# Two graph networks on one core: GpSimd instead of VectorE multiplies the adjacency with the triangle masks

## The chip, the cores and the metric

The kernel runs on one core of a Trainium2 chip. A core has five engines that work side by side, each through its own instructions in order: TensorE (PE in the profile, with PEld for its weight loads), VectorE (DVE), ScalarE (ACT), GpSimd (POOL) and SyncE (SP), which here only starts DMA transfers. They meet through semaphores: an instruction may wait until a counter has a value, and may raise one when it is done. The metric is the time of the whole program in microseconds (us). Before the change it is 1738.62 us, the median of three runs (1738.58 to 1738.7).

## The reference, cut to what matters

64 graphs of 128 nodes with 384 features go through two small graph networks of two layers each, with a residual around each network. The change touches the second network alone. For one graph and one layer it computes:

```
m_left  = h @ W_left.T ;  m_right = h @ W_right.T
u_left  = h @ m_left.T / sqrt(384) ;  u_right = h @ m_right.T / sqrt(384)
u = u_left * (triangle of adj with its diagonal) + u_right * (upper triangle of adj, transposed)
e = exp(u) * adj
ctx = (e / sum(e)) @ (h @ W_lin.T + b_lin)
h = relu(layer_norm(ctx))
...
out = x + h        # after the second layer
```

The two masked adjacencies (one for each of the two score matrices) depend on the graph's adjacency alone, not on the features. The kernel calls them the sides.

## The kernel before, in words

The second network works on groups of two graphs (G = 2). Four groups are a flight, so the 64 graphs are 8 flights (`iters` = 8). A group's pass through one layer is a turn: turns 0 to 3 are the four groups in layer one, turns 4 to 7 the same groups in layer two, turn 8 is turn 0 of the next flight. Two turns make a pair, and each engine's program is written out by hand as a list of steps, one for each pair. Step 0 runs once; then a loop runs 7 times over the steps 1, 2, 3 and 4; the last flight ends with the steps 1, 2 and 3. Step 4 is the first step of the next flight, so turns 8 to 11 stand for turns 0 to 3 of that flight. While a pair is in its attention part, TensorE already makes the weight products of the pair behind it. All matmuls are split into a high and a low part of the numbers (names with `_hi` and `_lo`), three passes each.

What one turn asks of VectorE, in its order: `mask_scores` multiplies the scores in PSUM with the sides (line 1524, result `uT`), `add_sides` adds the two halves (line 1528), `linear_low` (line 1512), `mask_exp` multiplies the exponential with the transposed adjacency (line 1532, result `dT`), and `linear_bias` takes the linear product out of PSUM (line 1506, result `lin`). TensorE's next `linear` product waits for that last one (`lin_out`), since there is one PSUM buffer, `ps_lin`, for it.

In the first layer `mask_scores` waits for the sides (`sides_done`). They are kept in four buffers, one for each group of a flight, and serve both layers. `make_sides` makes them in two instructions (line 1457): transposed adjacency times one mask, and adjacency times the other, 128 partitions by 256 elements each. VectorE does this in the middle of step 1 (turn 3), of step 2 (turn 8), of step 4 (turn 9) and at the end of step 4 (turn 10). SyncE loads the adjacency into two buffers (`adj_in`) that are free once the sides are made.

GpSimd has little to do in this network: a power for each normalisation (`sigma`, line 1365, and `x_power`, line 1361), and in steps 2 and 3 the residual work of layer two, `res_scale` (line 1372) and `res_shift` (line 1379), two instructions of 128 by 384 for each turn. They write `x_out`, which has two buffers, so `res_scale` of turn 7 waits until the result of turn 5 has been stored (`out_stored`). That store is issued by SyncE after VectorE's `residual` of turn 5 (line 1489), which stands at the end of step 3.

Of the kernel before, what the change touches and what calls it, by code (L numbers as in the profile page):

```python
# [7 lines left out]
P = 128  # L8
S = 128
D = 384  # L10
KT = D // P
G = 2
# [12 lines left out]
ALU = mybir.AluOpType  # L25
# [83 lines left out]
def in_flight(it, q, per_group, n):  # L109

    return it * (FLIGHT * per_group) + (q * per_group + n)


def loads_of(it, q):

    return 16 * (FLIGHT // 2) * it + 16 * (q // 2 + 1)


def flight_of(j):

    return j // TURNS * FLIGHT + j % FLIGHT
# [747 lines left out]
def network_two(nc, sems, shared, one, x1, adj, adj_t, weights, out):  # L869
# [16 lines left out]
    with ExitStack() as ctx:  # L886
# [95 lines left out]
        def sync(sp):  # L982
            def group(tensor_g, i, q):
                return tensor_g[bass.ds(i * FLIGHT + q, 1)].rearrange("a p b d -> (a p) b d")

            def load_x(i, q):
                sp.dma_start(x_in[q % 2][:], group(x_g, i, q)).then_inc(x_loaded[q % 2], 16)

            def load_res(i, q):
                sp.dma_start(x_res[q % 2][:], group(x_g, i, q)).then_inc(res_loaded[q % 2], 16)  # L990

            def load_adj(i, q):
                sp.dma_start(adj_in[q % 2][:], group(adj_g, i, q)).then_inc(adj_loaded[q % 2], 16)

            def load_adjT(i, q):
                sp.dma_start(adjT[q][:], group(adj_t_g, i, q)).then_inc(adjT_loaded[q], 16)

            def store_out(i, q):
                sp.wait_ge(sum_ready, in_flight(i, q, G, G))
                sp.dma_start(group(out_g, i, q), x_out[q % 2][:]).then_inc(out_stored[q % 2], 16)  # L1000

            def turn(it, more):

                sp.wait_ge(sides_done, in_flight(it, 2, 2, 2))
                load_adj(it + 1, 0)
                sp.wait_ge(sides_done, in_flight(it, 3, 2, 2))
                load_adj(it + 1, 1)
                sp.wait_ge(dT_ready, after_turn(it, 4, 1, 1))
                load_adjT(it + 1, 0)
                sp.wait_ge(sides_done, in_flight(it, 4, 2, 2))  # L1010
                load_adj(it + 1, 2)
                sp.wait_ge(dT_ready, after_turn(it, 5, 1, 1))
                load_adjT(it + 1, 1)
                sp.wait_ge(o_ready, after_turn(it, 8, 1, 1))
                load_x(it + 1, 2)
                sp.wait_ge(o_ready, after_turn(it, 9, 1, 1))
                load_x(it + 1, 3)
                sp.wait_ge(dT_ready, after_turn(it, 6, 1, 1))
                load_adjT(it + 1, 2)
                store_out(it, 0)  # L1020
                load_res(it, 2)
                sp.wait_ge(dT_ready, after_turn(it, 7, 1, 1))
                load_adjT(it + 1, 3)
                if more:
                    sp.wait_ge(o_ready, after_turn(it, 10, 1, 1))
                    load_x(it + 2, 0)
                    sp.wait_ge(o_ready, after_turn(it, 11, 1, 1))
                    load_x(it + 2, 1)
                store_out(it, 1)
                load_res(it, 3)  # L1030
                sp.wait_ge(sides_done, in_flight(it, 5, 2, 2))
                load_adj(it + 1, 3)
                store_out(it, 2)
                load_res(it + 1, 0)
                store_out(it, 3)
                load_res(it + 1, 1)

            for q in range(FLIGHT):
                load_adjT(0, q)
            for t in range(2):  # L1040

                sp.wait_ge(first.x_loaded[t], 16 * (ones + 1))
                sp.sem_inc(x_loaded[t], 16)
                sp.wait_ge(first.o_ready, after(ones - 1, 4 + t, 1, 1))
                sp.wait_ge(shared.x1_stored[t], 48)
                load_x(0, 2 + t)
                sp.wait_ge(first.adj_loaded[t], 16 * (ones + 1))
                sp.sem_inc(adj_loaded[t], 16)
            sp.wait_ge(first.x1_ready, after_group(ones - 1, 0, G, G))
            sp.dma_start(x_g[x_g.shape[0] - 2], x_out[0][:]).then_inc(shared.x1_stored[0], 16)  # L1050
            load_res(0, 0)
            sp.wait_ge(sides_done, 2)
            load_adj(0, 2)
            for t in range(2):
                sp.wait_ge(o_ready, 2 + t + 1)
                load_x(1, t)
            sp.wait_ge(sides_done, 4)
            load_adj(0, 3)
            sp.wait_ge(last_summed, G)
            load_res(0, 1)  # L1060
            sp.dma_start(x_g[x_g.shape[0] - 1], x_out[1][:]).then_inc(shared.x1_stored[1], 16)
            for t in range(2):
                sp.wait_ge(shared.x1_stored[t], 16 * (ones + 1))
                sp.sem_inc(out_stored[t], 16)
            with sp.Fori(0, iters - 2) as it:
                turn(it, True)
            turn(iters - 2, False)
            for q in range(FLIGHT - 1):
                store_out(iters - 1, q)
                if q < 2:  # L1070
                    load_res(iters - 1, q + 2)
            for b in range(G):
                sp.wait_ge(final_sum, b + 1)
                sp.dma_start(out_g[out_g.shape[0] - 1][:, b, :], x_out[1][:, b, :]).then_inc(out_stored[1], 16)
            for t in range(2):
                sp.wait_ge(out_stored[t], 16 * (iters * FLIGHT // 2 + 1 + t))
# [280 lines left out]
        def gpsimd(pool):  # L1357
            def x_power(it, j):
                q = flight_of(j)
                pool.wait_ge(x_var_ready, in_flight(it, q, 1, 1))  # L1360
                pool.tensor_tensor(x_rstd[q % 2][:], x_var[:], minus_half[:], ALU.pow).then_inc(x_rstd_ready, 1)  # L1361

            def sigma(it, j):
                pool.wait_ge(c_var_ready, after_turn(it, j, 1, 1))
                pool.tensor_tensor(c_sigma[:], c_var[:], half[:], ALU.pow).then_inc(c_sigma_ready, 1)  # L1365
# [16 lines left out]
            def step(it, pair, final=False):  # L1382
                j = 2 * pair
                ends = pair in (2, 3)
                if ends and not final:
                    x_power(it, j + 4)
                sigma(it, j)
                if ends:
                    res_scale(it, j)
                if ends and not final:  # L1390
                    x_power(it, j + 5)
                if ends:
                    res_shift(it, j)
                sigma(it, j + 1)
                if ends and not (final and pair == 3):
                    res_scale(it, j + 1)
                    res_shift(it, j + 1)

            pool.memset(half[:], 0.5).then_inc(half_ready, 1)
            pool.memset(lin_hi[:, :, ONE:ONE + 1].bitcast(F32), 1.0).then_inc(ones_ready, 1)  # L1400
# [2 lines left out]
            pool.memset(lin_lo[:, :, ONE + 1:ONE + 2].bitcast(F32), 0.0).then_inc(ones_ready, 1)  # L1403
            pool.sem_inc(x_rstd_ready, 2)
            x_power(0, 2)
            x_power(0, 3)
            pool.wait_ge(first.res_o_ready, after_group(ones - 1, 1, 1, 1))
            pool.wait_ge(shared.x1_stored[1], 16 * ones)
# [15 lines left out]
        def vector(dve):  # L1424
# [21 lines left out]
            def x_shift_of(it, j):  # L1446
                q = flight_of(j)
                dve.wait_ge(x_rstd_ready, in_flight(it, q, 1, 1))
                shift_of(x_shift[q % 2], x_mv[q % 2], x_rstd[q % 2]).then_inc(x_shift_ready, 1)

            def make_sides(it, j):
                q = flight_of(j)
                dve.wait_ge(adj_loaded[q % 2], loads_of(it, q))
                dve.wait_ge(adjT_loaded[q % FLIGHT], 16 * it + 16 * (q // FLIGHT + 1))
                for m, a in ((0, adjT[q % FLIGHT]), (1, adj_in[q % 2])):
                    mask = const[:, C_LEFT + m, :].unsqueeze(1).to_broadcast([P, G, S])
                    dve.tensor_tensor(sides[q % FLIGHT][:, :, m, :], a[:], mask, ALU.mult).then_inc(sides_done, 1)

            def inverse_sum(it, j, b):
                dve.wait_ge(ctx_psum, after_turn(it, j, G, b + 1))  # L1460
# [108 lines left out]
            def step(it, pair, final=False, opening=False):  # L1569
# [7 lines left out]
                linear_bias(it, j, 1)  # L1577
                exp_low(it, j)
                linear_low(it, j, 1)
                if pair == 1:  # L1580
                    make_sides(it, 3)
                if pair == 2 and not final:
                    make_sides(it, 8)
                if pair == 3:
                    residual(it, 4)
                if pair == 4:
                    make_sides(it, 9)
                linear_bias(it, j + 1, 0)
                if opening:
                    last_residual()  # L1590
# [53 lines left out]
                    residual(it, 5, (1,))  # L1644
                if pair == 4:
                    residual(it, 7, (1,))
                if pair in (0, 4):
                    make_sides(it, j + 2)
                linear_bias(it, j + 2, 0)
                if not last_two:  # L1650
                    hT_low(it, j + 5)
# [6 lines left out]
            x_stats_of(0, 2)  # L1658
            factor_low(0, 0, 0)
            x_shift_of(0, 2)  # L1660
            make_sides(0, 0)
            factor_low(0, 0, 1)
            x_stats_of(0, 3)
            factor_low(0, 0, 2)
# [2 lines left out]
            hT_low(0, 2)  # L1667
            linear_bias(0, 0, 0)
            factor_low(0, 0, 4)
            make_sides(0, 1)  # L1670
            factor_low(0, 0, 5)
            hT_low(0, 3)
            step(0, 0, opening=True)
# [84 lines left out]
```

## Time and profile before

| | before |
|---|---|
| time, median of 3 runs | 1738.62 us |
| time of the profiled execution | 1738.63 us |
| its span | 1736.9 us |
| PE busy | 1714.8 us (99% of the span) |
| DVE busy | 1427.1 us (82%) |
| ACT busy | 998.7 us (58%) |
| POOL busy | 734.1 us (42%) |

The span goes from the first to the last instruction of the profiled execution; 1.7 us of the time lie outside it. A share is the engine's busy time over the whole span. The first network takes roughly the first half of the span, in which GpSimd is busier than in the second. A tenth of busy time that an engine lacks is no loss by itself: what counts is whether another engine waits for it.

### The profile page before, as it was taken

How to read it: one execution, taken by the hardware profiler on the slowest of the kernel's cores; microseconds unless marked ns; L12 is line 12 of the kernel's file. 1: busy time of each engine (PE TensorE's matmuls, PEld its weight loads, DVE VectorE, ACT ScalarE, POOL GpSimd, SP SyncE). 2: the span in 40 equal slices, each digit the busy share in tenths (PEclk: the TensorE clock that was granted, in tenths of full speed). 3: DMA queues.
4: the chain of work that ended last, by engine and by line, in shares of the span. 5: the costliest groups of instructions: out<-in, count | busy, mean ns of one | idle time of the engine just before them, and what ended most of it. 6: DMA issues, size and time to landing. Idle time of an engine off the chain costs nothing.

```text
span 1736.9 us, 33339 instructions
## 1 busy us (share of the span) xinstructions
PE 1714.8 (99%) x10090; PEld 1624.6 (94%) x10090; DVE 1427.1 (82%) x3911; ACT 998.7 (58%) x2124; POOL 734.1 (42%) x927
## 2 busy tenths in 40 slices
PE   9999999999999999999999999999999999999996
PEld 8999999999999999999989989899888889898895
DVE  7888888888888888888877878878788787887867
ACT  5555555566555655556655565565655646556553
POOL 4655566655566555668621402213032230312203
PEclk9999999999999999999999999999999999999998
DMA  5211111111111101121220212202022020120201
GB/s 205 62 42 30 60 51 57 42 43 47 51 57 59 44 30 60 51 94 47 96 64 22 71 46 61 69 21 84 31 61 73 27 82 27 58 72 27 64 19 55
DMA packets 82301, 98.37 MB, mean 57 GB/s; under 512 B 5200, under 2 KB 80592, under 8 KB 82256
## 3 DMA queue, kind: packets, MB, share of 16 engines
q1 hardware_dynamic: 81392, 96.43, 17.8%
q10 hardware_dynamic: 864, 1.44, 0.2%
q8 instruction: 16, 0.26, 0.1%
q14 instruction: 29, 0.24, 0.0%
HBM read 72.69 MB, written 25.17 MB: 56 GB/s over the span
## 4 chain that ended last, share of the span: by engine, by line
PE 90%; DVE 4%; issue 2%; ACT 2%; POOL 1%; DMA 0%; ACTq 0%; SPq 0%; DVEq 0%; POOLq 0%
PE n_ps_w L71 11%; PE n_ps_w L81 11%; PE n_ps_w L76 11%; PE n_ps_wh L71 7%; PE n_ps_wh L76 7%; PE n_ps_wh L81 7%; PE n_ps_ctx L81 4%; PE n_ps_ctx L76 4%; PE n_ps_ctx L71 4%; PE n_ps_lin L71 3%; PE n_ps_lin L76 3%; PE n_ps_lin L81 3%; PE n_ps_u L1135 3%; PE n_ps_u L392 3%; PE n_ps_u L1137 2%; PE n_ps_u L1136 2%
## 5 line engine op out<-in xcount | busy, mean ns | idle before, releaser
L598 POOL TENSOR_TENSOR n_proj_lo<-n_proj,n_proj_hi 128x384 fp32r<-128x384 f32 x256 | 262.8, 1029 | 59.5 <-ACT n_proj_hi L516 59.2
L71 PE MATMUL n_ps_w<-n_w_hi,hT_pair 128*128 128x384 f32 x1152 | 271.0, 343 | 0.3 <-DVE n_w_lo L835 0.3
L81 PE MATMUL n_ps_w<-n_w_lo,hT_pair 128*128 128x384 f32 x1152 | 262.2, 335 | 0.0
L76 PE MATMUL n_ps_w<-n_w_hi,hT_pair 128*128 128x384 f32 x1152 | 262.1, 335 | 0.0
L516 ACT ACTIVATE n_proj_hi<-n_proj 128x384 fp32r<-128x384 f32 x256 | 132.9, 519 | 163.3 <-DVE n_proj L778 162.2
L1365 POOL TENSOR_TENSOR n_c_sigma<-n_c_var,n_half 128x2 f32<-128x2 f32 x64 | 44.8, 700 | 392.7 <-DVE n_c_var L1474 392.6
L778 DVE TENSOR_TENSOR n_proj<-n_ps_w,row 128x384 f32<-128x384 f32 x256 | 142.0, 555 | 81.6 <-PE n_ps_w L81 75.7
L1258 ACT ACTIVATE n_wh_hi<-n_ps_wh 128x512 fp32r<-128x512 f32 x192 | 112.4, 586 | 165.9 <-PE n_ps_u L1137 126.9
L76 PEld LDWEIGHTS n_ps_w<-n_w_hi,hT_pair 128*128 128x128 f32 x1152 | 205.7, 188 | 0.0
L81 PEld LDWEIGHTS n_ps_w<-n_w_lo,hT_pair 128*128 128x128 f32 x1152 | 205.6, 188 | 0.0
L71 PEld LDWEIGHTS n_ps_w<-n_w_hi,hT_pair 128*128 128x128 f32 x1152 | 194.5, 189 | 0.5 <-issue 0.5
L1517 DVE TENSOR_TENSOR n_wh_lo<-n_ps_wh,n_wh_hi 128x512 fp32r<-128x512 f32 x192 | 131.5, 686 | 48.0 <-ACT n_wh_hi L1258 47.0
L512 ACT ACTIVATE n_u_cross<-n_ps_u 128x256 fp32r<-128x256 f32 x64 | 24.7, 385 | 176.9 <-PE n_ps_u L392 176.9
L608 POOL TENSOR_TENSOR n_c_var<-n_c_mv,n_eps_den 128x2 f32<-128x2 f32 x64 | 16.8, 263 | 233.8 <-DVE n_c_mv L725 233.8
L1265 ACT ACTIVATE n_lin_hi<-n_lin 128x384 fp32r<-128x384 f32 x128 | 67.2, 525 | 71.2 <-DVE n_lin L1506 65.5
L1372 POOL TENSOR_TENSOR x_out<-ctx_o,row 128x384 f32<-128x384 f32 x62 | 63.0, 1039 | 98.9 <-ACT ctx_o L1232 50.4
L1232 ACT ACTIVATE ctx_o<-ctx_o,n_c_shift,n_c_rstd 128x384 f32<-128x384 f32 x126 | 82.2, 699 | 19.7 <-DVE n_c_shift L1431 19.7
L1361 POOL TENSOR_TENSOR n_x_rstd<-n_x_var,minus_half 128x2 f32<-128x2 f32 x30 | 20.8, 694 | 169.5 <-DVE n_x_var L1444 169.5
L715 DVE SCALAR_TENSOR_TENSOR ctx_o<-n_own,n_diag,n_ps_ctx 128x384 f32<-128x384 f32 x128 | 77.4, 605 | 12.4 <-PE n_ps_ctx L81 12.4
L1506 DVE TENSOR_TENSOR n_lin<-n_ps_lin,row 128x384 f32<-128x384 f32 x128 | 70.6, 552 | 20.2 <-PE n_ps_lin L81 19.6
L489 ACT ACTIVATE ctx_o<-ctx_o,n_c_shift,n_c_rstd 128x384 f32<-128x384 f32 x126 | 81.6, 695 | 1.6 <-POOL n_c_shift L614 1.6
L1512 DVE TENSOR_TENSOR n_lin_lo<-n_lin,n_lin_hi 128x384 fp32r<-128x384 f32 x128 | 76.5, 597 | 3.9 <-ACT n_lin_hi L1265 2.6
(185 smaller groups left out, 4782.3 us busy)
## 6 DMA issues: line engine op xcount, KB each, us to landing
x_res<-x SPq DMA_DIRECT2D x64, 384.0 KB, 3.6
x_in<-x SPq DMA_DIRECT2D x63, 384.0 KB, 3.2
x<-x_out SPq DMA_DIRECT2D x32, 384.0 KB, 2.8
out<-x_out SPq DMA_DIRECT2D x31, 384.0 KB, 2.8
adj_in<-adj SPq DMA_DIRECT2D x64, 128.0 KB, 2.2
n_w_raw<-weights SPq DMA_DIRECT2D x8, 576.0 KB, 5.8
adjT<-adj_t SPq DMA_DIRECT2D x32, 128.0 KB, 2.1
w_raw<-weights SPq DMA_DIRECT2D x3, 576.0 KB, 12.0
```

Of the source, the lines that this page charges most:

```text
L71: pe.matmul(out, a_hi, b_hi, start=(i == 0), stop=False)
L76: pe.matmul(out, a_lo, b_hi, start=False, stop=False)
L81: last = pe.matmul(out, a_hi, b_lo, start=False, stop=(i == len(pairs) - 1))
L489: last = act.activation(ctx_o[s][:, b, :], ctx_o[s][:, b, :], ACT.Identity, bias=c_shift[:, b:b + 1], scale=c_rstd[:, b:b + 1])
L516: act.activation(proj_hi[:, b, m], proj[:, b, m], ACT.Copy).then_inc(proj_hi_ready, 1)
L598: pool.tensor_tensor(proj_lo[:, b, m], proj[:, b, m], proj_hi[:, b, m].bitcast(F32), ALU.subtract).then_inc(proj_lo_ready, 1)
L715: dve.scalar_tensor_tensor(out=ctx_o[s][:, b, :], in0=own[:, b, :], scalar=diag[:, b:b + 1], in1=ps_ctx[:, b, 0:D], op0=ALU.mult, op1=ALU. ...
L778: dve.tensor_tensor(out, ps_w[:, n % 3, 0:D], row[:, ROW_BIAS + (k % STEPS // STREAMS) * 3 + m, :], ALU.add).then_inc(proj_out, 1)
L1232: last = act.activation(ctx_o[t][:, b, :], ctx_o[t][:, b, :], ACT.Identity, bias=c_shift[:, b:b + 1], scale=c_rstd[:, b:b + 1])
L1258: act.activation(wh_hi[:, u // 2, u % 2], ps_wh[:, u % 2], ACT.Copy).then_inc(wh_hi_ready, 1)
L1512: dve.tensor_tensor(lin_lo[:, b, 0:D], lin[:, b, :], lin_hi[:, b, 0:D].bitcast(F32), ALU.subtract).then_inc(lin_lo_ready[b], 1)
L1517: dve.tensor_tensor(wh_lo[:, u // 2, u % 2], ps_wh[:, u % 2], wh_hi[:, u // 2, u % 2].bitcast(F32), ALU.subtract).then_inc(wh_lo_ready, 1)
```

## The change

GpSimd makes the sides, and VectorE doesn't. `make_sides` moves from VectorE's program to GpSimd's, with the same two instructions for each turn. GpSimd makes them at other places: those of turns 0 and 1 at the start of the network, those of turns 2 and 3 (and 10 and 11) at the end of steps 0 and 4, and those of turns 8 and 9 at the end of step 3, behind the residual work of turns 6 and 7. A wait is added for turns 8 and later, that `mask_scores` of the second layer has read the buffer (`uT2_done`). In SyncE's program the load of the adjacency that follows the sides of turn 8 moves behind the stores and loads of turns 4 and 5.

```diff
@@ SyncE, turn
-                sp.wait_ge(sides_done, in_flight(it, 4, 2, 2))
-                load_adj(it + 1, 2)
...
                 store_out(it, 1)
                 load_res(it, 3)
+                sp.wait_ge(sides_done, in_flight(it, 4, 2, 2))
+                load_adj(it + 1, 2)
                 sp.wait_ge(sides_done, in_flight(it, 5, 2, 2))
                 load_adj(it + 1, 3)
@@ GpSimd
+            def make_sides(it, j):
+                q = flight_of(j)
+                pool.wait_ge(adj_loaded[q % 2], loads_of(it, q))
+                pool.wait_ge(adjT_loaded[q % FLIGHT], 16 * it + 16 * (q // FLIGHT + 1))
+                if j >= TURNS:
+
+                    pool.wait_ge(uT2_done, after_turn(it, j - FLIGHT, 1, 1))
+                for m, a in ((0, adjT[q % FLIGHT]), (1, adj_in[q % 2])):
+                    mask = const[:, C_LEFT + m, :].unsqueeze(1).to_broadcast([P, G, S])
+                    pool.tensor_tensor(sides[q % FLIGHT][:, :, m, :], a[:], mask, ALU.mult).then_inc(sides_done, 1)
@@ GpSimd, step
+                if pair in (0, 4):
+                    make_sides(it, j + 2)
+                    make_sides(it, j + 3)
+                if pair == 3 and not final:
+                    make_sides(it, 8)
+                    make_sides(it, 9)
@@ GpSimd, start
             x_power(0, 2)
+            make_sides(0, 0)
+            make_sides(0, 1)
             x_power(0, 3)
@@ VectorE: its make_sides and the calls of it go
-                if pair == 1:
-                    make_sides(it, 3)
-                if pair == 2 and not final:
-                    make_sides(it, 8)
...
-                if pair == 4:
-                    make_sides(it, 9)
...
-                if pair in (0, 4):
-                    make_sides(it, j + 2)
...
-            make_sides(0, 0)
...
-                make_sides(0, 1)
```

GpSimd's program at the end of step 3 and in step 4 of the loop, before the change (`x_out` is the residual work of turn 7, the two `n_c_sigma` are the powers of turns 8 and 9):

```order
L1372 TENSOR_TENSOR x_out<-ctx_o,row 128x384 [waits n2_out_stored1,n2_res_o_ready]
L1372 TENSOR_TENSOR x_out<-ctx_o,row 128x384
L1379 TENSOR_TENSOR x_out<-x_out,row 128x384 [waits n2_scaled_ready] x2
L1364 REGISTER_ALU
L1365 TENSOR_TENSOR n_c_sigma<-n_c_var,n_half 128x2 [waits n2_c_var_ready]
L1364 REGISTER_ALU
L1365 TENSOR_TENSOR n_c_sigma<-n_c_var,n_half 128x2 [waits n2_c_var_ready]
```

And the same place now (the lines of `res_scale` and `res_shift` are 1383 and 1390 here, that of the power 1376):

```order
L1383 TENSOR_TENSOR x_out<-ctx_o,row 128x384 [waits n2_out_stored1,n2_res_o_ready]
L1383 TENSOR_TENSOR x_out<-ctx_o,row 128x384
L1390 TENSOR_TENSOR x_out<-x_out,row 128x384 [waits n2_scaled_ready] x2
L1365 REGISTER_ALU
L1366 ISA [waits n2_adj_loaded0]
L1372 TENSOR_TENSOR n_sides<-adjT,const 128x2x128 [waits n2_uT2_done,n2_adjT_loaded0]
L1372 TENSOR_TENSOR n_sides<-adj_in,const 128x2x128
L1372 TENSOR_TENSOR n_sides<-adjT,const 128x2x128 [waits n2_uT2_done,n2_adjT_loaded1,n2_adj_loaded1]
L1372 TENSOR_TENSOR n_sides<-adj_in,const 128x2x128
L1375 REGISTER_ALU
L1376 TENSOR_TENSOR n_c_sigma<-n_c_var,n_half 128x2 [waits n2_c_var_ready]
```

The sides of turns 8 and 9 now stand behind `res_scale` of turn 7 and its wait for the store (`out_stored1`).

VectorE's program at the end of step 3 and the start of step 4, before (the first row is the residual of turn 5, `n_uT<-n_ps_u,n_sides` is `mask_scores` of turn 8):

```order
L1489 SCALAR_TENSOR_TENSOR x_out<-x_out,x_res 128x384 [waits n2_shifted_done,n2_res_loaded1]
L1506 TENSOR_TENSOR n_lin<-n_ps_lin,row 128x384 [waits n2_lin_psum]
L1497 SCALAR_TENSOR_TENSOR n_hT_pair<-n_ps_oT,n_hT_pair 128x6x128 [waits n2_hT_hi_ready]
L1524 TENSOR_TENSOR n_uT<-n_ps_u,n_sides 128x512 [waits n2_u_psum,n2_sides_done]
L1528 TENSOR_TENSOR n_uT<-n_uT 128x256 [waits n2_uT2_done]
L1512 TENSOR_TENSOR n_lin_lo<-n_lin,n_lin_hi 128x384 [waits n2_lin_hi_ready,n2_lin_out]
L1532 TENSOR_TENSOR n_dT<-n_prob,adjT 128x256 [waits n2_exp_done]
L1506 TENSOR_TENSOR n_lin<-n_ps_lin,row 128x384 [waits n2_lin_psum]
L1537 TENSOR_TENSOR n_dT_lo<-n_dT,n_dT_hi 128x256 [waits n2_dT_hi_ready,n2_dT_ready]
L1512 TENSOR_TENSOR n_lin_lo<-n_lin,n_lin_hi 128x384 [waits n2_lin_hi_ready,n2_lin_out]
L1457 TENSOR_TENSOR n_sides<-adjT,const 128x2x128 [waits n2_adjT_loaded1,n2_adj_loaded1]
L1457 TENSOR_TENSOR n_sides<-adj_in,const 128x2x128
```

And now:

```order
L1500 SCALAR_TENSOR_TENSOR x_out<-x_out,x_res 128x384 [waits n2_shifted_done,n2_res_loaded1]
L1517 TENSOR_TENSOR n_lin<-n_ps_lin,row 128x384 [waits n2_lin_psum]
L1508 SCALAR_TENSOR_TENSOR n_hT_pair<-n_ps_oT,n_hT_pair 128x6x128 [waits n2_hT_hi_ready]
L1535 TENSOR_TENSOR n_uT<-n_ps_u,n_sides 128x512 [waits n2_u_psum,n2_sides_done]
L1539 TENSOR_TENSOR n_uT<-n_uT 128x256 [waits n2_uT2_done]
L1523 TENSOR_TENSOR n_lin_lo<-n_lin,n_lin_hi 128x384 [waits n2_lin_hi_ready,n2_lin_out]
L1543 TENSOR_TENSOR n_dT<-n_prob,adjT 128x256 [waits n2_exp_done]
L1517 TENSOR_TENSOR n_lin<-n_ps_lin,row 128x384 [waits n2_lin_psum]
L1548 TENSOR_TENSOR n_dT_lo<-n_dT,n_dT_hi 128x256 [waits n2_dT_hi_ready,n2_dT_ready]
L1523 TENSOR_TENSOR n_lin_lo<-n_lin,n_lin_hi 128x384 [waits n2_lin_hi_ready,n2_lin_out]
```

On VectorE the order of what stays is the same; the two instructions of the sides are gone from here, and the wait of `mask_scores` for `sides_done` is now a wait for GpSimd.

## Rows read from the trace of the kernel before

**Rows 1.** The page: busy time by engine (us, share, instructions), and the chain.

```profile
PE 1714.8 (99%) x10090; PEld 1624.6 (94%) x10090; DVE 1427.1 (82%) x3911; ACT 998.7 (58%) x2124; POOL 734.1 (42%) x927
...
PE 90%; DVE 4%; issue 2%; ACT 2%; POOL 1%; DMA 0%; ACTq 0%; SPq 0%; DVEq 0%; POOLq 0%
```

**Rows 2.** Waits of PE, whole span: us in total, times, longest us.

```profile
PE n_ps_u L1135 <- DVE n_wh_lo L1517: 1.8, 7, 0.3
PE n_ps_ctx L76 <- DVE n_dT_lo L1537: 1.4, 1, 1.4
```

**Rows 3.** Groups by line, DVE, whole span: busy us, mean ns | idle before.

```profile
L1457 DVE TENSOR_TENSOR n_sides<-adjT,const 128x256 f32<-128x256 f32 x32 | 19.2, 599 | 4.0 <-DMA adjT<-adj_t 4.0
...
L1457 DVE TENSOR_TENSOR n_sides<-adj_in,const 128x256 f32<-128x256 f32 x32 | 14.2, 443 | 0.0
```

**Rows 4.** Timeline, POOL, 1062 to 1118: start us, duration us, what [idle before].

```profile
1068.25 1.98 POOL L1372 TENSOR_TENSOR x_out<-ctx_o,row 128x384 f32<-128x384 f32 x2 [2.12 <-ACT ctx_o L1232]
1070.19 1.99 POOL L1379 TENSOR_TENSOR x_out<-x_out,row 128x384 f32<-128x384 f32 x2
...
1099.69 2.17 POOL L1372 TENSOR_TENSOR x_out<-ctx_o,row 128x384 f32<-128x384 f32 x2 [6.75 <-DMA out<-x_out]
1101.81 2.49 POOL L1379 TENSOR_TENSOR x_out<-x_out,row 128x384 f32<-128x384 f32 x2
...
1116.37 0.69 POOL L1365 TENSOR_TENSOR n_c_sigma<-n_c_var,n_half 128x2 f32<-128x2 f32 x1 [4.86 <-DVE n_c_var L1474]
```

**Rows 5.** Timeline, DVE, 1062 to 1120.

```profile
1071.21 0.69 DVE L1524 TENSOR_TENSOR n_uT<-n_ps_u,n_sides 128x512 f32<-128x512 f32 x1 [0.51 <-PE n_ps_u L1137]
...
1072.95 0.43 DVE L1532 TENSOR_TENSOR n_dT<-n_prob,adjT 128x256 f32<-128x256 f32 x1
1073.29 0.55 DVE L1506 TENSOR_TENSOR n_lin<-n_ps_lin,row 128x384 f32<-128x384 f32 x1
...
1096.10 0.55 DVE L1489 SCALAR_TENSOR_TENSOR x_out<-x_out,x_res 128x384 f32<-128x384 f32 x1
...
1098.10 0.69 DVE L1524 TENSOR_TENSOR n_uT<-n_ps_u,n_sides 128x512 f32<-128x512 f32 x1
...
1099.73 1.25 DVE L1532 TENSOR_TENSOR n_dT<-n_prob,adjT 128x256 f32<-128x256 f32 x1
1100.90 0.55 DVE L1506 TENSOR_TENSOR n_lin<-n_ps_lin,row 128x384 f32<-128x384 f32 x1
...
1118.71 0.96 DVE L1501 TENSOR_TENSOR hT_pair<-n_hT,hT_pair 128x768 fp32r<-128x768 f32 x1 [1.05 <-ACT hT_pair L1251]
```

**Rows 6.** Timeline, PE, 1062 to 1121.

```profile
1100.79 0.86 PE L81 MATMUL n_ps_wh<-n_hT_pair,next_hi 128*128 128x512 f32 x3
1101.50 0.79 PE L71 MATMUL n_ps_lin<-next_hi,hT_pair 128*128 128x384 f32 x3
...
1120.31 0.82 PE L1085 MATMUL n_ps_oT<-const,ctx_o 128*128 128x128 f32 x6
```

**Rows 7.** Timeline, all engines, 990 to 995 (the loop's first round).

```profile
993.93 2.30 POOL L1372 TENSOR_TENSOR x_out<-ctx_o,row 128x384 f32<-128x384 f32 x2 [8.10 <-DMA out<-x_out]
...
994.38 0.69 PE L71 MATMUL n_ps_lin<-next_hi,hT_pair 128*128 128x384 f32 x3
```

**Rows 8.** Groups by line and shape, POOL, whole span.

```profile
L608 POOL TENSOR_TENSOR n_c_var<-n_c_mv,n_eps_den 128x2 f32<-128x2 f32 x64 | 16.8, 263 | 233.8 <-DVE n_c_mv L725 233.8
```

**Rows 9.** Stretches of 0.5 us: each engine's busy us (instructions), PEclk, DMA, GB/s.

```profile
1719.50:1720.00 0.50, 0.50 (x4) 0.20 (x2) 0.50 (x2) 0.47 (x2) 0.00 (x0) 1.00 0.00 0
...
1723.00:1723.50 0.50, 0.39 (x2) 0.26 (x1) 0.50 (x2) 0.50 (x2) 0.00 (x0) 0.80 0.00 0
1723.50:1724.00 0.50, 0.40 (x1) 0.00 (x0) 0.45 (x4) 0.50 (x2) 0.00 (x0) 0.50 0.00 0
```

**Rows 10.** Timeline, PE, the program's first matmuls; second row from 5.9 on.

```profile
1.00 6.89 PE L457 MATMUL n_ps_w<-n_ident_r 128*128 128x512 f32 x18 [1.00 <-POOL n_ident_r L662]
...
5.43 2.46 PE L457 MATMUL n_ps_w<-n_ident_r 128*128 128x512 f32 x8
```

More of the change, by code:

```diff
@@ L1449, in x_shift_of @@
                 shift_of(x_shift[q % 2], x_mv[q % 2], x_rstd[q % 2]).then_inc(x_shift_ready, 1)
[L1451 to L1457, printed above, removed]
             def inverse_sum(it, j, b):
```

## The prediction, made before the changed kernel ran

> **What bounds the kernel now.** I read the page's busy times first: PE is busy for 1714.8 of 1736.9 us, and the chain of what ended last lies on PE for 90% [rows 1]. Then the waits of PE: after the first network they are few and short, 1.8 us in seven places for `wh_lo` and one of 1.4 us in the program's tail [rows 2]. So TensorE sets the pace, and the other engines matter only where they would make it wait. VectorE's sides cost it 19.2 + 14.2 = 33.4 us in 64 instructions [rows 3], but nothing of that is time on TensorE's path. The change can therefore give at most about 3 us back (the two rows of waits), and its price is whatever new wait it makes. The third view is thus the timeline of POOL, DVE and PE at the one place where the moved work has a consumer close behind it: the seam between step 3 and step 4, seven times in the loop.
>
> **What the seam looks like before** (second round of the loop). VectorE starts `mask_scores` of turn 8 at 1098.10 and ends `linear_bias` of that turn at 1100.90 + 0.55 = 1101.45 [rows 5]; TensorE's next linear product starts at 1101.50 [rows 6], that is just as its PSUM buffer comes free. TensorE was about to be free then anyway: the three matmuls that start at 1100.79 take 3 x 0.234 = 0.70 us from start to start. There is no slack here at all. GpSimd at the same time waits 6.75 us for a store, starts `res_scale` of turn 7 at 1099.69, and ends `res_shift` at 1101.81 + 2.49 = 1104.30 [rows 4]. The store is that of turn 5, which VectorE finishes at 1096.10 + 0.55 = 1096.65 [rows 5], so GpSimd cannot start before 1099.69 whatever else changes.
>
> **The change, part by part.**
>
> *Sides of turns 8 and 9 behind `res_shift` of turn 7.* GpSimd is in order, so the sides of turn 8 come after 1099.69 plus the residual work. Without VectorE beside it the four residual instructions take 3.93 us (1068.25 to 1070.19 + 1.99 [rows 4]), and VectorE will stand still there. That is 1103.62. How long one side takes on GpSimd no row shows. The ends are 0.26 us (the same operation on 128x2 [rows 8]) and 0.99 us (128x384, half of 1.98 [rows 4]). On the line between the two, 256 elements are 0.26 + 0.73 x 254/382 = 0.75 us, which I take; the operation is the same, only the mask is read again for the second graph. Two of them end at 1105.12. So `mask_scores` starts near 1105.15 instead of 1098.10, 7 us late.
>
> *What is queued behind it.* On VectorE: `add_sides`, `linear_low`, `mask_exp` and then `linear_bias`, for which TensorE waits. In a seam without disturbance that is 1073.29 + 0.55 - 1071.21 = 2.63 us [rows 5]. But GpSimd makes the sides of turn 9 in just that time. What then happens the trace shows: `mask_exp` takes 0.43 us alone and 1.25 us beside `res_scale` [rows 5], as if it waited out the GpSimd instruction in front of it. One such wait is up to 0.75 us here, two are up to 1.5, none is possible; I take 0.62, 3.25 us in all. TensorE goes on at 1105.15 + 3.25 + 0.05 = 1108.45 instead of 1101.50: a stall of **6.95 us**. By the ends of the unknowns it is 5.4 us (0.26 us a side, no wait) to 8.2 us (0.99 us a side, 1.3 us of waits). In the loop's first round the store lands later against TensorE's work: 993.93 and 994.38 [rows 7], so 0.45 us pass from one to the other instead of 1.81, and the stall is 6.95 + 1.36 = 8.3 us. Seven rounds: 6 x 6.95 + 8.3 = **50.0 us** (39 to 59).
>
> The Trainium skill (SBUF — State Buffer, Who interferes with whom) says that a VectorE instruction with two inputs in SBUF and a GpSimd instruction that reads SBUF exclude each other for a whole instruction. The 1.25 us against 0.43 agree with it; by the rule the move also brings VectorE no freedom while GpSimd works, and the term of 0.62 us stands.
>
> *TensorE's clock after each stall.* The granted clock is at its upper level (1.00, 2.4 GHz) through the loop. In the tail it falls to 0.50 (1.2 GHz): TensorE's dense work ends at about 1720.0 [rows 9], and in the stretch from 1723.00 the mean is 0.80, from 1723.50 on 0.50, although TensorE was still busy for most of these two stretches. A stall of 7 us without any matmul is the plainer case, so I expect the fall in each of the seven. How long the low level then lasts only the program's start can say: 10 matmuls of 512 columns start 0.443 us apart between 1.00 and 5.43, and 8 more take 2.46 us [rows 10], so two of these are as slow and the rest near 0.234; the low pace lasted some 5.3 us. In 5.3 us at 0.443 instead of 0.234 TensorE loses 5.3 x (1 - 0.234/0.443) = 2.5 us. Seven times: **17.5 us**. The ends are 0 (the clock stays up) and twice that, 35 us; I take the row of the start, the only one in which the clock rises.
>
> The Trainium skill (TensorE: Matmul & The Clock Gate, Part 1: The HAM clock gate) puts it as "the default state is throttled, and activity releases the throttle"; the fall in the tail agrees. By that rule the 17.5 us belong in the sum; without them it ends at 1788.6 us.
>
> *Sides of turns 10 and 11 behind the power of turn 9* (and of 2 and 3 in step 0). The power ends at 1116.37 + 0.69 = 1117.06 [rows 4], four sides at 0.75 end at 1120.06, and turn 10 needs them a few us later; not late. They run beside the low part of `hT`, 1118.71 to 1119.67 [rows 5], which TensorE's transpose at 1120.31 waits for [rows 6]: 0.64 us of slack. A wait for one GpSimd instruction fits into it, a wait for two costs up to 0.7 us, in eight rounds 0 to 5.5 us; I take 0, since `mask_exp` above waited out one.
>
> *The start of the network.* GpSimd puts four sides, 3.0 us, ahead of the second power there, where it has about as much idle time; VectorE loses as many instructions. I take 0, give or take 1 us.
>
> *SyncE.* The load behind the sides of turn 8 moves behind the store of turn 5 and the load after it. It thereby delays neither of these, and what it loads is needed most of a step later: 0. The two loads of the sides and the stores of step 4 come later by the stall itself, which all engines share.
>
> *VectorE's relief.* 33.4 us less work on an engine that is not the bound. It takes nothing from the seven waits of 0.25 us for `wh_lo`, which come from a ScalarE result; 0, at best 3 us.
>
> **Sum.** 50.0 + 17.5 = 67.5 us. The profiled execution took 1738.63 us (span 1736.9), the median of the runs is 1738.62, so both give **1806 us**.
>
> **The rivals.**
>
> *The clock stays up.* Then only the stalls count: 1738.6 + 50.0 = 1788.6 us. For it: nothing shows a stall inside the loop. Against it: in the tail TensorE was less idle than it is here, and the clock fell.
>
> *More than one place is late.* Sides of 0.99 us with two waits in the seam (59 us), the transposes late in eight rounds (5.5 us) and a low clock as long as in the start (17.5 us): 1738.6 + 82 = 1821 us. For it: 0.64 us of slack is little. Against it: it needs the far end of each.
>
> *The other side: not slower.* `mask_scores` would not wait if the sides of turn 8 were ready by 1098.10. That is so if `res_scale` of turn 7 starts 5.4 us or more ahead of it, at 1092.7. Then only VectorE's relief is left, up to 3 us: 1736 us. Against it: the store that `res_scale` waits for is issued after 1096.65, so the point cannot be reached unless the wait that the row names is not the real one. Only if TensorE had some 7 us of other work queued would the lateness be hidden, and rows 6 show it with none.
>
> **How the numbers follow.** The forecast (stalls and clock) has 0.76, the clock that stays up 0.12, more places late 0.08, not slower 0.04, divided evenly between no change and faster. The range goes from 1780 (the clock up and short stalls, 41 us) to 1826 (long stalls of 59 us, a clock that costs 28 us); below and above that lie the far ends of two terms at once. A change of under 0.2%, 3.5 us, could not be told from none here. Slower by more: 0.96; within: 0.02; faster: 0.02.
>
> **What would show it.** In the profile after: waits of DVE's `uT` for POOL's sides, seven of 7 us (the first longer), all in step 4; PE's waits for `lin`, seven of about 7 us, where rows 2 have none in the loop; a granted clock of 0.50 in the 4 to 6 us behind each; sides of about 0.75 us on POOL; `res_scale` of turn 7 still starting 3 us after the residual of turn 5. The prediction is wrong if PE shows no wait at the seam, and its size is wrong by 7 us for each us by which the seam's stall or its clock differs.

## The result and the profile after

The changed kernel takes **1801.28 us** (median of four runs, 1799.38 to 1802.24), the kernel before took 1738.66 us beside it (1738.58 to 1738.86). The ratio is 1.0359 with a 95% interval of 1.0344 to 1.0375: 62.6 us slower, where 67.5 were forecast. The profiled execution took 1800.93 us with a span of 1799.3 us, that is 62.4 us more span than before.

The page of the kernel after, busy time by engine, the chain, and the clock in 40 slices (compare [rows 1]):

```profile
PE 1730.9 (96%) x10090; PEld 1641.1 (91%) x10090; DVE 1401.3 (78%) x3847; ACT 999.4 (56%) x2124; POOL 778.9 (43%) x991
...
PE 86%; DVE 5%; POOL 3%; issue 3%; DMA 2%; ACT 2%; ACTq 0%; POOLq 0%; SPq 0%; DVEq 0%
...
PEclk9999999999999999999999999999999989989898
```

The clock's row on the page of the kernel before:

```profile
PEclk9999999999999999999999999999999999999998
```

VectorE lost 25.8 us of busy time and GpSimd gained 44.8. PE executes the same 10090 matmuls, yet is "busy" 16 us longer: that is not more work but slower work, and the row of the clock (tenths of the full clock) has the first hint, eights in the last fifth where before there was only the one in the tail. PE's share of the chain falls from 90% to 86%, while POOL's rises from 1% to 3% and DMA's from 0% to 2%.

The waits of PE and of DVE, whole span (us in total, times, longest; compare [rows 2]):

```profile
PE n_ps_lin L71 <- DVE n_lin L1517: 46.7, 8, 7.6
PE n_ps_u L1135 <- DVE n_wh_lo L1528: 2.0, 8, 0.3
...
DVE n_uT L1535 <- POOL n_sides L1372: 50.0, 7, 8.2
```

One row is new on PE, with seven long waits in the loop (the eighth, about 1 us, stands in the tail, before as well), and its cause is the one new row on DVE: `mask_scores` waits seven times for GpSimd's sides. No transpose of `hT` waits for VectorE.

The seam of the loop's second round, timeline of all engines (start us, duration us, what [idle before]; compare [rows 4 to 6]):

```profile
1108.66 1.99 POOL L1383 TENSOR_TENSOR x_out<-ctx_o,row 128x384 f32<-128x384 f32 x2 [6.76 <-DMA out<-x_out]
...
1109.76 0.87 PE L81 MATMUL n_ps_wh<-n_hT_pair,next_hi 128*128 128x512 f32 x3
...
1112.50 0.72 POOL L1372 TENSOR_TENSOR n_sides<-adjT,const 128x256 f32<-128x256 f32 x1
1113.18 0.72 POOL L1372 TENSOR_TENSOR n_sides<-adj_in,const 128x256 f32<-128x256 f32 x1
1113.86 0.72 POOL L1372 TENSOR_TENSOR n_sides<-adjT,const 128x256 f32<-128x256 f32 x1
...
1113.94 0.69 DVE L1535 TENSOR_TENSOR n_uT<-n_ps_u,n_sides 128x512 f32<-128x512 f32 x1 [6.98 <-POOL n_sides L1372]
...
1114.66 0.88 DVE L1539 TENSOR_TENSOR n_uT<-n_uT 128x256 f32<-128x256 f32 x1
...
1116.03 0.43 DVE L1543 TENSOR_TENSOR n_dT<-n_prob,adjT 128x256 f32<-128x256 f32 x1
1116.37 0.55 DVE L1517 TENSOR_TENSOR n_lin<-n_ps_lin,row 128x384 f32<-128x384 f32 x1
...
1116.98 1.33 PE L71 MATMUL n_ps_lin<-next_hi,hT_pair 128*128 128x384 f32 x3 [6.35 <-DVE n_lin L1517]
1118.11 1.16 PE L76 MATMUL n_ps_lin<-next_hi,hT_pair 128*128 128x384 f32 x3
...
1122.87 0.33 PE L71 MATMUL n_ps_ctx<-n_lin_hi,n_dT_hi 128*128 128x386 f32 x1
```

Read it down: the store of turn 5 releases `res_scale` (6.76 us of waiting, 6.75 before), the residual work takes 3.84 us, two sides 1.4 us, and only then does VectorE start `mask_scores`. TensorE, free at 1109.76 + 0.70 = 1110.46, goes on at 1116.98: a stall of 6.52 us. And it goes on slowly: three matmuls of `lin` take 1.16 us, and the first context matmul starts 5.89 us behind the first linear one. Before it was 3.80 us, from 1101.50 [rows 6] to this row of PE before:

```profile
1105.30 0.33 PE L71 MATMUL n_ps_ctx<-n_lin_hi,n_dT_hi 128*128 128x386 f32 x1
```

The clock there, stretches of 1 us of the kernel after (each engine's busy us and instructions, then PEclk, DMA share, GB/s); the first rows are of round two, the last one of round seven, where TensorE goes on at 1695.75:

```profile
1114.00:1115.00 1.00, 0.00 (x0) 0.00 (x0) 0.97 (x2) 0.00 (x0) 1.00 (x2) 0.91 0.02 6
1115.00:1116.00 1.00, 0.00 (x0) 0.00 (x0) 1.00 (x2) 0.42 (x1) 0.27 (x1) 0.50 0.43 126
...
1120.00:1121.00 1.00, 1.00 (x6) 1.00 (x6) 0.73 (x2) 0.00 (x0) 0.00 (x0) 0.50 0.00 0
1121.00:1122.00 1.00, 1.00 (x8) 1.00 (x7) 0.76 (x2) 0.00 (x0) 0.00 (x0) 0.68 0.00 0
1122.00:1123.00 1.00, 1.00 (x10) 1.00 (x10) 0.00 (x0) 0.00 (x0) 0.00 (x0) 1.00 0.29 104
...
1701.00:1702.00 1.00, 1.00 (x7) 1.00 (x7) 0.00 (x0) 0.00 (x0) 0.00 (x0) 0.55 0.53 181
```

A mean of 0.68 between 0.50 and 1.00 means (1.00 - 0.68) x 2 = 0.64 us at the low level (1.2 GHz), so in round two the upper level (2.4 GHz) comes back at 1121.64, 4.7 us behind 1116.98; in round seven at 1701.90, 6.2 us behind 1695.75.

**Where the time went.** The seven stalls, read as above, are 7.76 us in round one and 6.40 to 6.56 in the others, 46.8 us in all. From the first linear to the first context matmul the seven rounds take 5.29, 5.89, 6.22, 6.38, 6.50, 6.54 and 6.57 us, 43.4 in all, against 3.69 to 3.81 a round and 26.4 in all before: 17.0 us for the clock. Together 63.8 us, where the span grew by 62.4; the 1.4 us between them were won some 10 to 15 us behind the seams, where TensorE makes up 0.14 to 0.5 us in each round.

### The profile page after: what moved, and what is told of

Its sections match the earlier page's. It is cut to its first block, busy times and chain, and to the rows that moved or that the text cites. A ratio compares the mean times of both kernels' runs of the same rounds, so it can differ in the third digit from the quotient of the medians.

```text
span 1799.3 us, 33360 instructions
## 1 busy us (share of the span) xinstructions
PE 1730.9 (96%) x10090; PEld 1641.1 (91%) x10090; DVE 1401.3 (78%) x3847; ACT 999.4 (56%) x2124; POOL 778.9 (43%) x991
## 4 chain that ended last, share of the span: by engine, by line
PE 86%; DVE 5%; POOL 3%; issue 3%; DMA 2%; ACT 2%; ACTq 0%; POOLq 0%; SPq 0%; DVEq 0%
PE n_ps_w L71 11%; PE n_ps_w L81 11%; PE n_ps_w L76 11%; PE n_ps_wh L71 6%; PE n_ps_wh L76 6%; PE n_ps_wh L81 6%; PE n_ps_ctx L81 4%; PE n_ps_ctx L76 4%; PE n_ps_ctx L71 4%; PE n_ps_lin L71 3%; PE n_ps_lin L76 3%; PE n_ps_lin L81 3%; PE n_ps_u L392 2%; PE n_ps_u L1135 2%; PE n_ps_u L1136 2%
## 5 line engine op out<-in xcount | busy, mean ns | idle before, releaser
L1376 POOL TENSOR_TENSOR n_c_sigma<-n_c_var,n_half 128x2 f32<-128x2 f32 x64 | 44.8, 700 | 412.8 <-DVE n_c_var L1485 412.7
L1535 DVE TENSOR_TENSOR n_uT<-n_ps_u,n_sides 128x512 f32<-128x512 f32 x64 | 44.3, 692 | 90.8 <-POOL n_sides L1372 50.0
L1232 ACT ACTIVATE ctx_o<-ctx_o,n_c_shift,n_c_rstd 128x384 f32<-128x384 f32 x126 | 82.4, 701 | 19.7 <-DVE n_c_shift L1450 19.7
L1277 ACT ACTIVATE n_prob<-n_uT 128x256 f32<-128x256 f32 x64 | 26.5, 414 | 117.4 <-DVE n_uT L1539 117.4
```

The source lines that it names most:

```text
L1232: last = act.activation(ctx_o[t][:, b, :], ctx_o[t][:, b, :], ACT.Identity, bias=c_shift[:, b:b + 1], scale=c_rstd[:, b:b + 1])
```

## The experiments

The theory: the seam costs a stall, because GpSimd is in order and the sides of turns 8 and 9 stand behind a wait for a store; each stall costs TensorE's clock as well; the rest of the change is free. The rivals: the sides of the other turns (2, 3, 10, 11 and the start) or SyncE's order have a part in it, or GpSimd can't make these sides without a loss wherever they stand.

**The sides ahead of the residual work (e1_ahead), and split around it (e2_split).** Of the changed kernel the calls in GpSimd's step 3 move:

```diff
+                if pair == 3 and not final:
+                    make_sides(it, 8)
+                    make_sides(it, 9)
                 if ends and not (final and pair == 3):
                     res_scale(it, j + 1)
                     res_shift(it, j + 1)
...
-                if pair == 3 and not final:
-                    make_sides(it, 8)
-                    make_sides(it, 9)
```

In e2_split only `make_sides(it, 8)` moves up.

> The sides of turns 8 and 9 are made by GpSimd as in the change, but ahead of the residual work of turn 7, in the 6.75 us in which GpSimd waits for the store; all else is the change. Theory (the whole loss is that these sides stand behind that wait; the clock falls only because of the stall): no stall, no fall of the clock, 1738.7 us, between 1736 and 1740. Rival 1 (GpSimd's reads of SBUF slow VectorE wherever the sides are made): still 5 us or more above before, 1744 or more. Rival 2 (the order of SyncE's loads, which is the change's here too): near 1801.

> Only the sides of turn 8 go ahead of the residual work of turn 7; those of turn 9 stay behind it. Theory (turn 8 alone is late, turn 9 is needed 8 us later): 1739 us, at most 1742. Rival (both are needed at the seam, or the sides of turn 9 beside VectorE's work cost about the 0.35 us a round by which the seam was longer than an undisturbed one, or more): 1741 to 1755.

Measured: e1_ahead 1741.61 us (1741.38 to 1741.92) against 1738.56, ratio 1.0018 (1.0009 to 1.0027). The stall is gone and the clock stays up, so the place on GpSimd's queue is the cause of nearly all of the 62.6 us. But 3.1 us stay, more than the theory allowed (1740 us at most) and less than its first rival asked (1744 or more). PE's waits in e1_ahead show where, and the timeline of its second round why:

```profile
PE n_ps_u L1135 <- DVE n_wh_lo L1528: 7.0, 8, 1.0
```

```profile
1093.18 0.74 POOL L1372 TENSOR_TENSOR n_sides<-adjT,const 128x256 f32<-128x256 f32 x1
...
1093.37 0.58 DVE L1489 TENSOR_SCALAR n_c_sigma_eps<-n_c_sigma 128x2 f32<-128x2 f32 x1
...
1094.18 0.45 DVE L1450 SCALAR_TENSOR_TENSOR n_c_shift<-n_c_mv,n_c_rstd 128x2 f32<-128x2 f32 x1
...
1094.67 1.31 ACT L1232 ACTIVATE ctx_o<-ctx_o,n_c_shift,n_c_rstd 128x384 f32<-128x384 f32 x2 [1.94 <-DVE n_c_shift L1450]
...
1096.49 0.69 DVE L1528 TENSOR_TENSOR n_wh_lo<-n_ps_wh,n_wh_hi 128x512 fp32r<-128x512 f32 x1 [1.86 <-ACT n_wh_hi L1258]
...
1097.33 0.36 PE L1135 MATMUL n_ps_u<-n_wh_hi,hT_pair 128*128 128x256 f32 x1 [0.96 <-DVE n_wh_lo L1528]
```

Two tiny instructions on the path of turn 7's normalisation take 0.58 and 0.45 us beside GpSimd's sides (both take 0.16 without, below). ScalarE normalises that much later, makes `wh_hi` later, and TensorE's wait for `wh_lo` grows from 0.25 us to 0.96 in each round: 7.0 us in all against 1.8 [rows 2].

e2_split took 1745.88 us (1745.66 to 1746.2), ratio 1.0042 (1.0027 to 1.0057), above the theory's 1742 and in the range of its rival: it has the same wait (7.0 us) and keeps a part of the lateness, since the sides of turn 9 are now what comes late, by 0.64 us in the second round. Moving half of the sides doesn't halve the stall; it nearly removes it, because it was the two sides of turn 8 that were late by 7 us.

**Only SyncE's order (e4_loads).** The kernel before, with the load behind the sides of turn 8 moved as in the change:

```diff
-                sp.wait_ge(sides_done, in_flight(it, 4, 2, 2))
-                load_adj(it + 1, 2)
...
                 load_res(it, 3)
+                sp.wait_ge(sides_done, in_flight(it, 4, 2, 2))
+                load_adj(it + 1, 2)
```

> The kernel before, with the change in SyncE's order alone (the load of the adjacency that follows the sides of turn 8 moves behind the stores and loads of turns 4 and 5); VectorE makes all sides as before. Theory: 1738.7 us, no difference beyond 0.1%. Rival (the moved load is late and makes part of the loss): 1742 or more.

Measured: 1738.67 us (1738.21 to 1739.04), ratio 1.0001 (0.9991 to 1.001). SyncE's order costs nothing by itself.

**The stall filled with matmuls (e3_fill).** The changed kernel, and at the seam TensorE gets 46 matmuls of 256 columns into a part of a PSUM tile that nothing reads; they add no result.

```diff
+FILL = 46
...
+                if pair == 4:
+                    for _ in range(FILL):
+                        pe.matmul(ps_oT[:, 768:1024], hT_hi[0][:, 0, 0], wh_hi[:, 0, :, 0:S], start=True, stop=True)
                 linear(it, j + 1, 0)
```

> The change, with 46 matmuls of 256 columns put ahead of TensorE's wait at the seam, into a part of PSUM that nothing reads: some 5.4 us of the 6.5 us stall are filled. Theory (behind each stall TensorE runs at 1.2 GHz for some us, 2.4 us of loss a round, and this is apart from the stall): the clock stays at 1.00, the stall's end does not move, 1801 - 17 = 1784 us, and the spread of the runs shrinks. Rival (the slow matmuls behind the stall have another cause, or the stall's end moves): 1799 or more.

Measured: 1786.0 us (1784.4 to 1786.72), ratio 1.0269 (1.0254 to 1.0285), 15.3 us less than the changed kernel although it computes 322 matmuls more. The timeline and the stretches of e3_fill in the same round:

```profile
1110.78 5.61 PE L1159 MATMUL n_ps_oT<-n_wh_hi,hT_pair 128*128 128x256 f32 x46
...
1117.43 0.81 PE L71 MATMUL n_ps_lin<-next_hi,hT_pair 128*128 128x384 f32 x3 [1.05 <-DVE n_lin L1521]
1118.08 0.69 PE L76 MATMUL n_ps_lin<-next_hi,hT_pair 128*128 128x384 f32 x3
```

```profile
1115.00:1116.00 1.00, 1.00 (x11) 1.00 (x10) 0.97 (x3) 0.00 (x0) 0.72 (x2) 1.00 0.42 124
...
1118.00:1119.00 1.00, 1.00 (x8) 1.00 (x7) 0.56 (x1) 0.00 (x0) 0.00 (x0) 1.00 0.00 0
```

`lin` still starts as late (1110.78 to 1117.43 is 6.65 us), but at 1.00, and its three matmuls take 0.69 us instead of 1.16. So the clock is a cost of its own, beside the stall.

In round one the 46 matmuls leave 2.3 us idle instead of some 1.0, and there the clock still falls, about 1.3 us after TensorE has gone on:

```profile
1002.51 0.79 PE L71 MATMUL n_ps_lin<-next_hi,hT_pair 128*128 128x384 f32 x3 [2.30 <-DVE n_lin L1521]
```

```profile
1004.00:1005.00 1.00, 1.00 (x6) 1.00 (x5) 0.29 (x1) 0.00 (x0) 0.00 (x0) 0.50 0.00 0
```

From the first linear to the first context matmul that round takes 5.33 us, the six others 3.79 to 3.82, as before the change: 28.2 us in all against the changed kernel's 43.4. The way to the first linear matmul is 0.9 us longer in the sum, since VectorE's waits for the sides are longer here (50.8 us against 50.0). By the trace that makes 14.3 us, and the spans of the two profiled executions differ by 14.2; the medians differ by 15.3. The spread of the runs did not shrink as expected: 2.3 us here against 2.9.

**A longer stall (e5_swap).** The changed kernel with the sides of turn 9 made before those of turn 8, so that `mask_scores` of turn 8 waits for all four:

```diff
-                sp.wait_ge(sides_done, in_flight(it, 4, 2, 2))
+                sp.wait_ge(sides_done, in_flight(it, 5, 2, 2))
                 load_adj(it + 1, 2)
...
+                    make_sides(it, 9)
                     make_sides(it, 8)
-                    make_sides(it, 9)
...
-                    dve.wait_ge(sides_done, in_flight(it, flight_of(j), 2, 2))
+                    dve.wait_ge(sides_done, in_flight(it, 5 if j == 8 else flight_of(j), 2, 2))
```

> The change, with the sides of turn 9 made ahead of those of turn 8 (both still behind the residual work of turn 7; the waits for them name the later count). Theory (each us of lateness of turn 8's sides is paid in full in each of seven rounds, and GpSimd's sides beside VectorE's work at the seam cost 0.35 us a round): 1.37 us later, 0.35 us of contention less, 7 x 1.02 = 7 us more, 1808 us. Rival 1 (the contention costs nothing there): 7 x 1.37 = 9.6 us more, 1811. Rival 2 (the stall is not set by turn 8's sides): 1801.

Measured: 1803.75 us (1802.18 to 1804.63), ratio 1.0377 (1.0361 to 1.0393); the theory's 1808 was too high, and the rivals' 1811 and 1801 were not met either. The timeline of e5_swap in round two, its waits of PE, and its stretches:

```profile
1115.74 0.69 DVE L1535 TENSOR_TENSOR n_uT<-n_ps_u,n_sides 128x512 f32<-128x512 f32 x1 [8.36 <-POOL n_sides L1372]
1116.47 0.42 DVE L1539 TENSOR_TENSOR n_uT<-n_uT 128x256 f32<-128x256 f32 x1
...
1117.72 0.55 DVE L1517 TENSOR_TENSOR n_lin<-n_ps_lin,row 128x384 f32<-128x384 f32 x1
...
1118.32 1.33 PE L71 MATMUL n_ps_lin<-next_hi,hT_pair 128*128 128x384 f32 x3 [7.27 <-DVE n_lin L1517]
```

```profile
PE n_ps_lin L71 <- DVE n_lin L1517: 52.6, 8, 8.2
```

```profile
1115.00:1116.00 1.00, 0.00 (x0) 0.00 (x0) 0.26 (x1) 0.00 (x0) 0.71 (x2) 0.52 0.00 0
...
1121.00:1122.00 1.00, 1.00 (x6) 1.00 (x6) 0.39 (x1) 0.00 (x0) 0.00 (x0) 0.56 0.00 0
```

The stall part came as its step says: `mask_scores` is 1.3 to 1.4 us later, `add_sides` runs alone (0.42 instead of 0.88), and PE's waits grow by 5.9 us. But the low clock began only 0.2 us later than in the changed kernel (1115.04 against 1114.82) and ended 0.2 us later (1121.88 against 1121.64), while TensorE went on 1.34 us later. So more of the low time fell into the stall and less into work: from the first linear to the first context matmul the seven rounds take 5.15 to 5.75 us, 38.9 in all, 4.5 less than in the changed kernel. 5.9 - 4.5 = 1.4 us; the spans of the profiled executions differ by 1.3. The stall's length and the clock's cost are thus not two terms that can simply be added up with fixed sizes: in these two executions the longer stall gave back three quarters of its own price. By the medians, each against its own runs of the kernel before, it cost 2.7 us (65.3 against 62.6), so over half came back.

**The sides ahead of the residual work, but behind turn 7's `c_shift` (e6_after_shift).** e1_ahead with one wait more, so that the two tiny instructions are over:

```diff
+                if pair == 3 and not final:
+                    pool.wait_ge(c_shift_ready, after_turn(it, j + 1, 1, 1))
+                    make_sides(it, 8)
+                    make_sides(it, 9)
```

> As e1_ahead, but GpSimd begins the sides of turns 8 and 9 only when VectorE has made the shift of turn 7 (c_shift). Theory (e1_ahead lost its 3 us because the sides stood directly behind the power of turn 7 and held up VectorE's two-input and small instructions on the way to that shift, 0.58 and 0.45 us where before has 0.16 each, 0.71 us a round on the chain to TensorE's scores): 1741.6 - 7 x 0.71 = 1736.6 us, at most 1738.6. Rival (the loss of e1_ahead comes from the moved work as such, or from GpSimd's reads anywhere in step 3): 1741 or more.

Measured: **1736.45 us** (1736.07 to 1736.9) against 1738.44, ratio 0.9989 (0.998 to 0.9998): faster than both kernels, by 2.0 us against the one before, a small gain, but the slowest of its 11 runs is faster than the fastest of the 19 before. The timeline and PE's waits of e6_after_shift in the same place as above:

```profile
1092.42 0.16 DVE L1490 TENSOR_SCALAR n_c_sigma_eps<-n_c_sigma 128x2 f32<-128x2 f32 x1
...
1092.82 0.16 DVE L1451 SCALAR_TENSOR_TENSOR n_c_shift<-n_c_mv,n_c_rstd 128x2 f32<-128x2 f32 x1
...
1093.28 0.74 POOL L1372 TENSOR_TENSOR n_sides<-adjT,const 128x256 f32<-128x256 f32 x1 [1.01 <-DVE n_c_shift L1451]
...
1094.84 0.69 DVE L1529 TENSOR_TENSOR n_wh_lo<-n_ps_wh,n_wh_hi 128x512 fp32r<-128x512 f32 x1 [1.86 <-ACT n_wh_hi L1258]
```

```profile
PE n_ps_u L1135 <- DVE n_wh_lo L1529: 2.0, 8, 0.3
```

The two take 0.16 us each and the wait for `wh_lo` is back at 2.0 us. e1_ahead and e6_after_shift differ in this wait alone, and PE's waits for `wh_lo` by 5.0 us. Each against its own runs of the kernel before, the one is 3.05 us slower and the other 1.99 us faster: the same 5.0 us. They are the price of GpSimd's sides beside these two instructions. In the changed kernel the same two take 0.64 and 0.45 us beside the sides of turns 10 and 11 (at 1134.30 and 1135.18), and no wait of TensorE for `wh_lo` is longer than 0.3 us: what the disturbance costs depends on the place. That the same sides at another place win 2.0 us also refutes the rival that GpSimd can't make them without a loss.

**The sides at the start of step 3 (e7_start3).** The same two calls ahead of everything that GpSimd does in step 3, behind a wait for `dT` of turn 6 (`pool.wait_ge(dT_ready, after_turn(it, j, 1, 1))`).

> The sides of turns 8 and 9 go to the start of step 3, behind the masked exponential of turn 6 (dT), where GpSimd waits 6.4 us for VectorE's statistics. Theory (GpSimd's reads cost only where VectorE's chain has no slack; here its next consumer on TensorE is 3 us away): 1736 to 1739 us. Rival (GpSimd's reads cost wherever VectorE has two-input instructions): 1741 or more.

Measured: 1743.08 us (1742.81 to 1743.36), ratio 1.0026 (1.0016 to 1.0036), above the theory's 1739 and in the range of its rival. The timeline of e7_start3, GpSimd and VectorE in round two, and its waits of PE:

```profile
1072.69 0.55 DVE L1524 TENSOR_TENSOR n_lin_lo<-n_lin,n_lin_hi 128x384 fp32r<-128x384 f32 x1
...
1074.93 1.09 DVE L1524 TENSOR_TENSOR n_lin_lo<-n_lin,n_lin_hi 128x384 fp32r<-128x384 f32 x1
1075.57 1.07 POOL L1372 TENSOR_TENSOR n_sides<-adjT,const 128x256 f32<-128x256 f32 x1
1075.95 2.11 DVE L1501 SCALAR_TENSOR_TENSOR x_out<-x_out,x_res 128x384 f32<-128x384 f32 x2
1076.59 1.05 POOL L1372 TENSOR_TENSOR n_sides<-adj_in,const 128x256 f32<-128x256 f32 x1
```

```profile
PE n_ps_u L1135 <- DVE n_wh_lo L1529: 4.9, 8, 0.7
```

The two engines slow each other: `linear_low` 1.09 us instead of 0.55, two instructions of the residual 2.11 instead of 1.02 (in the kernel before, at 1074.98), the sides 1.05 instead of 0.74. VectorE is then late with what TensorE needs, and PE's waits for `wh_lo` grow from 2.0 to 4.9 us; the rest of the loss, some 0.5 us a round, lies in smaller gaps of PE in step 3, which no run here takes apart. e6_after_shift and e7_start3 differ in the place of the same four instructions and the wait ahead of them, and by 6.6 us.

## Why the prediction was right, and where its sizes were off

- **GpSimd's wait for the store.** As forecast: `res_scale` of turn 7 starts 3.0 us behind the residual of turn 5 and waits 6.76 us. This is what makes the sides late.
- **A side on GpSimd, 0.75 us by the line between two shapes.** Measured 0.72 us here, 0.73 to 0.74 in the median, one starting 0.68 us behind the other. `mask_scores` starts 3.48 us behind the point where TensorE is free; 3.65 was forecast.
- **From `mask_scores` to the end of `linear_bias`, 3.25 us.** This term of the sum was too large: 2.98 us. There is one wait for a GpSimd instruction, as forecast, but it hits `add_sides` (0.88 instead of 0.43) and not `mask_exp`, and it costs the path 0.35 us, not 0.62.
- **The stalls, 50.0 us.** Measured 46.8: 0.17 + 0.27 us less in each of six rounds, and 7.76 instead of 8.3 in the first.
- **The clock, 17.5 us.** Measured 17.0 in the trace; e3_fill gave 15.3 of it back, with one of the seven falls left. The clock fell in each stall, and at 1.2 GHz TensorE worked for 3.3, 4.7, 5.4, 5.8, 6.0, 6.1 and 6.2 us in the seven rounds (read from stretches as above), 5.3 in the mean, which is what the program's start had shown [rows 10]. That the two agree is in part luck: the term was taken as the same in all rounds, and it is not (1.6 us in the first, 2.9 in the last), and in e5_swap the same reading gives 3.0 to 4.3 us, 3.9 in the mean. The rival in which the clock stays up falls.
- **Sides of turns 10 and 11, the start of the network.** Nothing, as forecast: no transpose waits for `hT`, and between the start and the first seam the kernel lies 0.1 us behind the one before. SyncE's order: nothing (e4_loads).
- **VectorE's relief, 0 us.** The step missed on the other side: it is worth 1.4 us in the changed kernel and 2.0 in e6_after_shift, where it stands alone. Nearly all of it comes from the seams and the 15 us behind them: in e6_after_shift TensorE gains some 0.1 us at the linear product in rounds two to six, and 0.13 to 0.5 us behind it in each round. In the kernel before, VectorE ran `mask_exp` into GpSimd's residual work there (1.25 us [rows 5]) and made the sides of turn 9 beside it (1.23 and 0.41 us, from 1103.36); in e6_after_shift `mask_exp` starts ahead of that work and takes 0.43 us, and the sides are gone from VectorE. Which of the two makes the relief was not tested.
- **The rival "not slower".** It named the condition, sides that are ready ahead of 1098.10, and the price, 1736 us. It did not hold for the changed kernel, since `res_scale` waits for the store; e6_after_shift fulfils it by going ahead of that wait, with 1736.45 us.

The sum of 67.5 us is 5.2 too high against the 62.3 us between the two profiled executions: 3.2 of the stalls, 0.5 of the clock and 1.4 of the relief, rounded. Against the medians it is 4.9 too high.

What stays open: why the low clock reaches further into the work from round to round. The traces show that it does, in the changed kernel and in e5_swap, and that TensorE's stall is as long in each of the last six rounds. They also show that the length of the stall alone does not fix when the clock falls: in the changed kernel the clock falls 4.2, 4.4, 5.1 and 5.5 us behind the start of the stall in the first four rounds and stays low for 6.8 us, and in the last three it falls 2.3 to 2.4 us behind it and stays low for 10.2 us. In e5_swap it stays low for 6.8 us in all seven. No run here takes this apart.

## What to carry to other kernels

Before work moves to an engine that looks idle, look at what stands ahead of the new place in that engine's queue: a wait that cost nothing (6.75 us of GpSimd for a store) becomes the wait of everything behind it. Price a stall of TensorE with the slow clock that follows it, about a third of the stall here, and don't count it in proportion to the stall. Then choose the place by what VectorE does in that moment: the same four instructions cost 62.6, 4.6 or 3.1 us or won 2.0, and the best place was found by letting GpSimd wait until the short instructions of the critical path were through.

## What the runs showed of the hardware

GpSimd's products disturb VectorE even where VectorE's instruction is tiny: 128 by 2 elements took 0.58 and 0.45 us beside them and 0.16 without (e1_ahead, e6_after_shift). Instructions with one input in PSUM were not disturbed: `wh_lo` took 0.69 us beside the sides in e6_after_shift, as elsewhere, and so did `mask_scores` in the changed kernel. That difference agrees with the Trainium skill (SBUF — State Buffer, Who interferes with whom), by which a VectorE instruction with two inputs in SBUF shares a read path with GpSimd and one with a single SBUF input does not, unless it runs in a two-port mode; `tensor_scalar` is among those that can. The instruction of 0.45 us has two inputs in SBUF; the one of 0.58 us is a TENSOR_SCALAR, and no run here shows in which mode it ran.

The times of kernels with a stall at the seam vary more from run to run: 2.9 us between the fastest and the slowest run of the changed kernel, 2.5 in e5_swap and 2.3 in e3_fill, against 0.3 in the kernel before beside the changed one. The mean granted clock goes some way with it: 0.983 in the fastest run of e5_swap and 0.981 in the slowest, 0.996 in the fastest of e3_fill and 0.995 in the others; in the changed kernel the slowest run has the lowest (0.978), but the fastest (0.980) not the highest (0.981). That the clock makes the spread is thus likely and was not tested.
